# Cached keys and the output product exchange their PSUM banks in a grouped-query attention kernel

### What does this kernel compute?

```python
q = _rope(_rmsnorm(q, q_norm_w), pos)
k = _rope(_rmsnorm(k, k_norm_w), pos)
kc = k_cache[block_table].reshape(bsz, L, HK, D)      # L = 512, HK = 8, D = 128
vc = v_cache[block_table].reshape(bsz, L, HK, D)
k_all = jnp.concatenate([kc, k], axis=1)
v_all = jnp.concatenate([vc, v], axis=1)
...
scores = jnp.einsum('bqhd,bkhd->bhqk', q, k_all) * SCALE
scores = jnp.where(valid[:, None, None, :], scores, -1e+30)
probs = jax.nn.softmax(scores, axis=-1)
o = jnp.einsum('bhqk,bkhd->bqhd', probs, v_all)
return jnp.einsum('bse,de->bsd', o.reshape(bsz, seqlen, HQ * D), Wo)
```

### What was edited?

The cached keys of every unit are turned into `ps_x` (before: only those of unit 0, and `ps_o1` for all others). The output product is accumulated in `ps_o1` (before: in `ps_x`) and added to `y` from there. The waits follow the banks: `turn_cached` no longer waits for `ot_lo_out`, `put_out` no longer waits for `y_added`, and the second half of the values product waits for `y_added` where it waited for `kc_lo_out`. The order of the instructions on every engine stays.

```diff
@@ ScalarE
-                    def cached_high(u, bank, first=False):
+                    def cached_high(u, first=False):
                         act.wait_ge(kc_turned, u + 1)
                         if not first:
                             act.wait_ge(scores, GROUP * (u - 1))
-                        copy(keys_of(kt_hi, u, 0, CACHE), bank[:, :]).then_inc(kc_hi_out, 1)
+                        copy(keys_of(kt_hi, u, 0, CACHE), ps_x[:, :]).then_inc(kc_hi_out, 1)
...
@@ TensorE
-                    def turn_cached(u, bank, evicted=None):
-
-                        if evicted is not None:
-                            pe.wait_ge(ot_lo_out, evicted)
+                    def turn_cached(u):
+
                         pe.wait_ge(k_in, 16 * (u + 1))
                         for c in range(CCH):
-                            mm = nc.tensor.transpose(bank[:, c * P:(c + 1) * P], k_raw[:, c * D:(c + 1) * D], ident[:, :])
+                            mm = nc.tensor.transpose(ps_x[:, c * P:(c + 1) * P], k_raw[:, c * D:(c + 1) * D], ident[:, :])
                         mm.then_inc(kc_turned, 1)
...
-                    def values(u, cached, first=False):
+                    def values(u, first=False):
...
                         for pair in (0, 1):
-                            if pair == 1:
-                                pe.wait_ge(kc_lo_out, cached)
+                            if pair == 1 and not first:
+                                pe.wait_ge(y_added, u)
...
-                    def put_out(u, first=False):
-
-                        if not first:
-                            pe.wait_ge(y_added, u)
+                    def put_out(u):
+
                         pe.wait_ge(ot_lo_out, 2 * u + 2)
                         for h in range(GROUP):
                             ot = ot_hi[:, h * P:(h + 1) * P], ot_lo[:, h * P:(h + 1) * P]
-                            mm = three(ps_x[:, :], ot, weight_rows(u, KT * WQKV + h * HID, HID), h == 0, h == GROUP - 1)
+                            mm = three(ps_o1[:, :], ot, weight_rows(u, KT * WQKV + h * HID, HID), h == 0, h == GROUP - 1)
                         mm.then_inc(out_proj, 1)
...
@@ VectorE
-                    def cached_low(u, bank):
+                    def cached_low(u):
                         dve.wait_ge(kc_hi_out, u + 1)
-                        rest(keys_of(kt_lo, u, 0, CACHE), bank[:, :], keys_of(kt_hi, u, 0, CACHE)).then_inc(kc_lo_out, 1)
+                        rest(keys_of(kt_lo, u, 0, CACHE), ps_x[:, :], keys_of(kt_hi, u, 0, CACHE)).then_inc(kc_lo_out, 1)
...
                     def add_out(u):
                         dve.wait_ge(out_proj, u + 1)
                         yb = y[:, bass.ds(u & 7, 1), :].rearrange("p a c -> p (a c)")
-                        nc.vector.tensor_tensor(yb, ps_x[:, :], yb, ALU.add).then_inc(y_added, 1)
+                        nc.vector.tensor_tensor(yb, ps_o1[:, :], yb, ALU.add).then_inc(y_added, 1)
```

More of the change, by code:

```diff
@@ L720, in step @@
                         if not last:
-                            cached_high(n + 1, ps_o1, first=not out)
+                            cached_high(n + 1, first=not out)
                             rotated_high(n + 1)
@@ L733, in _ @@
                     second_low_rank(B - 1)
-                    cached_high(0, ps_x, first=True)
+                    cached_high(0, first=True)
                     scale_key(0)
@@ L933, in put_out, with step @@
                             ot = ot_hi[:, h * P:(h + 1) * P], ot_lo[:, h * P:(h + 1) * P]
-                            mm = three(ps_x[:, :], ot, weight_rows(u, KT * WQKV + h * HID, HID), h == 0, h == GROUP - 1)
+                            mm = three(ps_o1[:, :], ot, weight_rows(u, KT * WQKV + h * HID, HID), h == 0, h == GROUP - 1)
                         mm.then_inc(out_proj, 1)
-                    def step(n, last, out=True, pv=True, first=False):
+                    def step(n, last, out=True, pv=True):
                         pe.wait_ge(qt_lo_out, n + 1)
@@ L945, in step @@
                             project_new_key(n + 1)
-                            turn_cached(n + 1, ps_o1, 2 * (n - 1) if out else None)
+                            turn_cached(n + 1)
                         if out:
-                            put_out(n - 2, first=first)
+                            put_out(n - 2)
                         if not last:
@@ L951, in step @@
                         if pv:
-                            values(n - 1, n + 1 if last else n + 2, first=not out)
+                            values(n - 1, first=not out)
                     pe.wait_ge(w_split, B)
@@ L959, in _ @@
                     turn(ps_t2, x2[:, slot(B - 1), :], t2_done)
-                    turn_cached(0, ps_x)
+                    turn_cached(0)
                     layer_2_in(B // 2 - 1, 1)
@@ L968, in _ @@
                     step(1, False, out=False)
-                    step(2, False, first=True)
-                    with pe.Fori(3, UNITS - 1) as n:
+                    with pe.Fori(2, UNITS - 1) as n:
                         step(n, False)
@@ L973, in _ @@
                     put_out(UNITS - 2)
-                    values(UNITS - 1, UNITS)
+                    values(UNITS - 1)
                     put_out(UNITS - 1)
@@ L1196, in step @@
                         if not last:
-                            cached_low(n + 1, ps_o1)
+                            cached_low(n + 1)
                             rotated_low(n + 1)
@@ L1216, in _ @@
                     gains(0)
-                    cached_low(0, ps_x)
+                    cached_low(0)
                     rotated_low(0)
```

### Where does the old version spend its time?

How to read it: one execution, slowest core, us unless ns; L and a number is a source line. 1 busy time by engine, 2 the same in 40 slices (tenths; PEclk the granted TensorE clock), 3 DMA queues, 4 the chain that set the end, 5 groups by cost and what they waited for, 6 DMA issues and landing times.

```text
span 1194.4 us, 27223 instructions
## 1 busy us (share of the span) xinstructions
PE 1140.0 (95%) x6112; PEld 967.9 (81%) x6112; DVE 852.1 (71%) x2167; ACT 683.5 (57%) x1914; POOL 475.5 (40%) x570
## 2 busy tenths in 40 slices
PE   7998799999999999999999999999999999999995
PEld 4655688888888888888888888888888888888874
DVE  2345777777777787777777777777777777777771
ACT  2223566666656666565665566665656655666650
POOL 7751333344433444333444334443434443333310
PEclk9999899999999999999999999999999999999998
DMA  6772477777777777777777777777777777666763
GB/s 185 238 264 104 171 248 239 244 242 248 243 243 237 246 241 254 240 234 249 240 247 244 245 238 245 241 253 242 231 251 238 249 242 243 218 229 223 253 217 128
DMA packets 83689, 277.31 MB, mean 232 GB/s; under 512 B 12632, under 2 KB 12760, under 8 KB 74458
## 3 DMA queue, kind: packets, MB, share of 16 engines
q1 hardware_dynamic: 52936, 194.28, 47.9%
q10 hardware_dynamic: 19586, 46.15, 13.5%
q0 software_dynamic: 11152, 36.72, 10.8%
HBM read 186.92 MB, written 90.18 MB: 232 GB/s over the span
## 4 chain that ended last, share of the span: by engine, by line
PE 80%; DVE 13%; issue 3%; DMA 2%; DVEq 1%; ACT 1%; POOL 0%; SPq 0%; ACTq 0%; POOLq 0%
PE ps_q L860 15%; PE ps_o L923 14%; PE ps_kv L860 7%; PE ps_s L760 6%; PE ps_s L762 6%; PE ps_s L761 6%; DVE blocks L1164 5%; PE ps_x L762 5%; PE ps_x L760 5%; PE ps_x L761 5%; DVE y L1157 4%; DVE kt_lo L1067 3%; PE ps_l L792 2%; PE ps_o L883 2%; PE ps_t L754 1%
## 5 line engine op out<-in xcount | busy, mean ns | idle before, releaser
L689 ACT ACTIVATE prob<-prob,low 128x640 f32<-128x640 f32 x256 | 210.2, 825 | 126.8 <-DVE low L1146 126.8
L923 PE MATMUL ps_o<-prob_t,v_raw 128*128 128x256 f32 x1024 | 250.6, 388 | 26.7 <-DVE kt_lo L1067 18.7
L923 PEld LDWEIGHTS ps_o<-prob_t,v_raw 128*128 128x128 f32 x1024 | 185.6, 191 | 73.0 <-DVE kt_lo L1067 43.5
L1146 DVE CUSTOM_DVE_ANT_0 prob<-ps_s,mask,q_gain 128x640 f32<-128x640 f32 x256 | 215.4, 878 | 36.3 <-PE ps_s L762 36.3
L1164 DVE STREAM_TRANSPOSE blocks<-prob 128x640 f32<-128x640 f32 x256 | 207.0, 827 | 2.0 <-ACT prob L694 2.0
L694 ACT ACTIVATE prob<-prob,inv 128x640 f32<-128x640 f32 x256 | 196.7, 816 | 0.6 <-DVE inv L1152 0.6
L760 PE MATMUL ps_s<-kt_hi,qt_hi 128*128 (+2 forms) x512 | 172.0, 336 | 5.3 <-DVE kt_lo L1067 3.8
L860 PE MATMUL ps_q<-w_hi,x_s 128*128 (+1 forms) x512 | 171.5, 395 | 0.0
L642 ACT ACTIVATE ot_hi<-ps_o 128x256 fp32r<-128x256 f32 x128 | 49.2, 384 | 213.2 <-PE ps_o L923 213.2
L762 PE MATMUL ps_s<-kt_hi,qt_lo 128*128 (+2 forms) x512 | 160.2, 313 | 0.0
L761 PE MATMUL ps_s<-kt_lo,qt_hi 128*128 (+2 forms) x512 | 160.0, 312 | 0.0
(11 more groups left out here) (138 smaller groups left out, 2206.2 us busy)
## 6 DMA issues: line engine op xcount, KB each, us to landing
prob_t<-blocks_placed SPq DMA_DIRECT2D x64, 1280.0 KB, 5.8
blocks_placed<-blocks ACTq DMA_DIRECT2D x128, 320.0 KB, 3.9
blocks_placed<-blocks SPq DMA_DIRECT2D x128, 320.0 KB, 4.8
x_s<-xt_split SPq DMA_DIRECT2D x64, 512.0 KB, 3.8
w_raw<-w_qkvo_dram SPq DMA_DIRECT2D x55, 320.0 KB, 3.9
w<-w_t_dram SPq DMA_DIRECT2D x8, 1024.0 KB, 5.9
xt_split<-x3t ACTq DMA_DIRECT2D x8, 512.0 KB, 3.8
w_raw<-w_qkvo_dram POOLq DMA_DIRECT2D x9, 320.0 KB, 4.4
```

Of the source, the lines that this page charges most:

```text
L689: nc.scalar.activation(prob[:, h, :], prob[:, h, :], ACT.Exp, bias=low[:, h:h + 1], scale=-1.0, accum_out=total[:, h:h + 1]).then_inc(exp_ ...
L923: mm = nc.tensor.matmul(ps_o[pair][:, 0:PAIR], v, turned_probs(c, pair), start=c == 0, stop=c == CH - 1)
L1146: nc.vector.tensor_tensor_reduce(out=prob[:, h, :], in0=ps_s[:, score_slot(h):score_slot(h) + KEYS], in1=mask[:, :], scale=q_gain[:, h:h + ...
```

### How fast was the old version?

| | before |
|---|---|
| time, median of 3 runs | 1200.32 us (1197.84 to 1202.65) |
| time of the profiled execution | 1196.06 us |
| its span | 1194.4 us |
| TensorE (PE) busy | 1140.0 us, 95% |
| VectorE (DVE) busy | 852.1 us, 71% |
| ScalarE (ACT) busy | 683.5 us, 57% |
| GpSimd (POOL) busy | 475.5 us, 40% |
| mean granted TensorE clock | 0.99 |
| HBM traffic | 277 MB, 232 GB/s |

### What was expected?

TensorE's program order was taken to set the end; 0.48 plus 0.10 us made 0.58 us a step, 34 us over some 59 steps, nearly all reaching the end: 1200.3 - 33 = 1167 us, range 1158 to 1182.

### Faster or slower?

Faster: a run takes 2.8% less time than it did.

The changed kernel takes 1167.15 us (median of 4 runs, 1163.71 to 1168.75) against 1200.57 us before (median of 4 runs, one more than in the table above): a ratio of 0.972, 95% interval 0.969 to 0.975.

A forecast was written before the change was run, and what follows sets the result against it.

The forecast's parts named there:

- the terms of the sum: Per step, second half of the values product: 0.48 us earlier start plus 0.10 us faster first eight products, 0.58 us; 34 us over some 59 steps.
- this one wait was the cause: TensorE between the values product's halves: its one recurring wait, on VectorE's eviction of cached keys, 18.4 us in 58 waits, goes.
- the wait costs more than its listed time: Second half of the values product: weight loads stall and the pipeline runs dry, so 0.58 us a step, not 0.31.
- the gain goes through to the end: Next step's scores: start 0.58 us earlier, still find keys, ended at 628.56 before last products at 629.07; nearly all gain arrives.
- the addition would not become the new wait: Second half of the values product: the output product's addition it now awaits ends at 625.71, before the values product is halfway.
- no instruction is added or removed: Whole kernel: the change adds and removes no instruction; no time was attached to this.
- The strongest way to no gain: Head of the values product: turned probabilities come no sooner, the wait moves there, time stays near 1198 us; "same" had 0.04.
- The clock: TensorE: a lower granted clock when it is busier would cost part of the gain; no size or separate chance given.

### Why was the prediction right?

The main cause: in each of some 60 steps (59 such waits in the whole trace) TensorE, the engine that sets the end, stood still before the second half of the values product, because VectorE read the cached keys out of that half's bank too late. The exchange of banks lets the second half wait for something that is long done, and shortens a step by 0.58 us, from 16.44 to 15.86 us between the starts of two values products (medians of 33 and 35 steps). The kernel falls from 1200.57 to 1167.15 us, 33.4 us; 1167 was forecast. That the number fits to the microsecond is partly luck: single executions of the changed kernel run from 1163.71 to 1168.75 us. The mechanism and the terms of the sum were right.

- **That this one wait was the cause** is shown from both sides. With the changed banks and only the old wait put back, the two other waits still dropped, the kernel took 1203.28 us, as much as before. With the old banks and waits, but the cached keys read out earlier, it took 1165.68 us, as little as with the change. So the banks were a means, and what they changed was when the wait is released.

- **That the wait costs more than its listed time** was the step that carried the size. The list of waits showed 18.4 us, 0.32 us in a step; the forecast counted 0.58. The trace bears the larger number out. In the changed kernel the halves start 2.16 us apart instead of 2.64 (0.48 us): 0.32 is the listed idle time, and 0.16 is the time by which a next product normally starts ahead of the end that the profile gives to the last one (a span of 0.379 us, starts 0.216 us apart). The first eight products after the wait take 1.83 us instead of 1.73 (0.10 us). All of that lies in the first of them: it starts together with its own weight load, since the loads had stood still for 0.72 us, and the second product follows it after 0.32 us instead of 0.22. In the changed kernel the load begins 0.22 us ahead of its product, while the first half is still running. The page "TensorE: Matmul & The Clock Gate" of the Trainium skill, section "Step-by-step: what each phase is for", says that the next weights can be loaded while products run; the trace agrees, with those 0.22 us.

- **That the gain goes through to the end** rested on the scores of the next step finding their keys ready. They do: in the step of the changed kernel that was read the last products of the second half start at 630.20, and VectorE has ended the new keys at 629.68. With the second half waiting for the next thing that VectorE finishes, it started 0.80 us later than with the old wait put back, and the kernel took 1253.72 us instead of 1203.28. Over the five kernels, with 2.16, 2.16, 2.64, 2.73 and 3.53 us between the starts of the halves, the time follows that distance: 1165.68, 1167.15, 1200.57, 1203.28 and 1253.72 us. This part of the kernel is bound by TensorE's order of instructions, and no later wait absorbs a part of the lateness that these runs can show.

- **That the addition would not become the new wait** held: in the step that was read the addition of the output product, for which the second half now waits, ends at 626.84, and the second half starts at 628.47.

- **That no instruction is added or removed** holds for the work of the engines (6112 products in both), not for the program: it has 27082 instructions against 27223, and waits are among them, since putting one wait back added 63. The count isn't what gave the time. With the old wait put back the kernel has 78 fewer than before and took 1203.28 us; with the cached keys read out earlier it has all 27223 and took 1165.68 us.

- **The strongest way to no gain**, that the turned probabilities come no sooner and the wait moves ahead of the values product, did not come about. Until 1150 us the changed kernel has one wait of 4.5 us for them, near the end of the pipeline, and none in the repeated steps between 160 and 1080 us. The clock did not fall either: between 200 and 1100 us it was granted in full (2.4 GHz) in both kernels.

The page "Perfetto Trace Analysis" of the Trainium skill has two sections that bear on how this was read. "Matmuls" advises to rotate independent groups of products through different PSUM banks, so that evacuation overlaps the next group; here that is worth 33 us, but with the old bank and an earlier evacuation the kernel took 1165.68 us, so the order of instructions can do the same. "Identifying the Most-Contended Engine" says that the busy share of products is a poor measure of headroom, and to look at weight loads. The trace agrees as far as it goes: before the change TensorE was already 95% busy by its products and 81% by its weight loads, and the change made these 97% and 84%.

### What carries over to other kernels?

Where an engine in program order sets the end and a small wait repeats in every step, follow it to what releases it, and ask whether the released instruction needs that event at all or only shares a buffer with it. Put the tenant that is read late into the bank whose next writer comes late; reading it out earlier in the other engine's order does the same. Price a wait on TensorE by the distance from start to start of the products around it, against an undisturbed pair; the listed idle time was little more than half of it here.

### What did the runs show of the hardware?

A busy share near the top hid a gap: TensorE was busy for 882.80 of 900 us, 98%, and still had 3.7% more products to give. Between 200 and 1100 us (the columns are busy us with instructions by engine, granted clock, DMA share, GB/s), first the kernel before, then the changed one:

```profile
200.00:1100.00 900.00, 882.80 (x4876) 773.82 (x4876) 691.39 (x1805) 558.85 (x1588) 357.85 (x433) 1.00 0.76 242
```

```profile
200.00:1100.00 900.00, 900.00 (x5054) 807.02 (x5054) 715.89 (x1869) 578.63 (x1646) 367.06 (x447) 1.00 0.79 250
```

TensorE's products went from 882.80 to 900.00 us busy, 1.9% more, while 3.7% more of them were done (5054 against 4876); weight loads went up by 4.3%.

A second wait in front of the same product seems to have a price when the product is late: with the wait for the addition, long met, standing ahead of the wait for the cached keys, the halves were 2.73 us apart instead of 2.64. VectorE was not later: in both kernels it ended the low part of the cached keys 2.59 us after the start of the first half. The first product of the second half followed that end by 0.05 us with one wait, and by 0.14 us with two. The number of waits was not varied by itself (the banks differ too), so this is a reading, not a finding.
